# A graph-attention kernel: one-pass float32 output projection, values' bias folded into the output bias, work moved between ScalarE, VectorE and GpSimd

**Profile.** One profiled execution on the slowest core, in us unless ns is written; L12 is line 12 of the kernel. 1 busy time (PEld: TensorE's weight loads), 2 busy tenths in 40 slices (PEclk: granted clock), 3 DMA queues, 4 the chain that ended last, 5 costly groups with the idle time before them and its releaser, 6 DMA issues.

```text
span 984.8 us, 25857 instructions
## 1 busy us (share of the span) xinstructions
PE 885.3 (90%) x7184; PEld 710.7 (72%) x7184; DVE 780.4 (79%) x2264; ACT 754.2 (77%) x1829; POOL 678.6 (69%) x998
## 2 busy tenths in 40 slices
PE   6898989989999898989989898998989899898873
PEld 5576877867787687767768677776868778676653
DVE  5877896878789797887978788797878869788733
ACT  3766977879597786969879696987969788796934
POOL 2746666686766768767686876768677666867844
PEclk9899999999999999999999999999999999999986
DMA  6323131322224132222413223141322314222000
GB/s 180 99 63 90 44 87 44 94 74 70 61 69 101 43 93 57 77 72 64 101 48 87 62 72 77 59 101 53 81 68 67 82 48 101 64 70 59 22 23 22
DMA packets 56400, 70.17 MB, mean 71 GB/s; under 512 B 13488, under 2 KB 31536, under 8 KB 56368
## 3 DMA queue, kind: packets, MB, share of 16 engines
q1 hardware_dynamic: 55856, 68.73, 26.0%
q0 software_dynamic: 512, 1.05, 0.4%
HBM read 11.01 MB, written 8.39 MB: 20 GB/s over the span
## 4 chain that ended last, share of the span: by engine, by line
PE 65%; issue 12%; DVE 11%; ACT 6%; POOL 4%; SPq 1%; DMA 1%; DVEq 1%; POOLq 0%; ACTq 0%
PE pt_bank L361 16%; PE o_bank L377 12%; PE s_bank L354 10%; PE m L327 6%; PE m L329 5%; PE m L328 5%; ACT probs L596 4%; PE m L406 4%; DVE probs L742 3%; PE m L489 3%; PE m L400 3%; DVE xt_lo L722 2%; POOL probs L951 2%; DVE row_min L742 1%; DVE y L769 1%
## 5 line engine op out<-in xcount | busy, mean ns | idle before, releaser
L951 POOL TENSOR_SCALAR probs<-probs,rden 128x512 f32<-128x512 f32 x512 | 373.5, 741 | 213.0 <-DVE rden L748 207.3
L596 ACT ACTIVATE probs<-probs,row_min 128x512 f32<-128x512 f32 x512 | 369.1, 732 | 6.2 <-DVE row_min L742 6.2
L742 DVE CUSTOM_DVE_ANT_0 probs<-s_bank,mask 128x512 f32<-128x512 f32 x512 | 348.9, 682 | 14.0 <-PE s_bank L354 2.1
L361 PE MATMUL pt_bank<-ident,probs 128*128 128x128 f32 x2048 | 282.9, 277 | 33.7 <-POOL probs L951 28.6
L361 PEld LDWEIGHTS pt_bank<-ident,probs 128*128 128x128 f32 x2048 | 233.8, 142 | 61.8 <-POOL probs L951 47.5
L354 PE MATMUL s_bank<-k_stack,q_stack 96*128 96x512 f32 x512 | 209.5, 465 | 33.2 <-DVE row_min L742 27.7
L603 ACT COPY pt<-pt_bank 128x512 f32<-128x512 f32 x256 | 153.0, 598 | 85.2 <-PE pt_bank L361 84.3
L754 DVE COPY pt<-pt_bank 128x512 f32<-128x512 f32 x256 | 173.6, 678 | 26.5 <-PE pt_bank L361 26.1
L354 PEld LDWEIGHTS s_bank<-k_stack,q_stack 96*128 96x128 f32 x512 | 86.1, 191 | 92.6 <-DVE row_min L742 55.5
L377 PE MATMUL o_bank<-pt,v_cur 128*32 128x256 f32 x2048 | 126.8, 389 | 0.0
L985 POOL TENSOR_TENSOR edge<-edge,p1t 128x512 f32<-128x512 f32 x64 | 83.1, 1301 | 33.6 <-ACT p1t L613 33.6
(11 more groups left out here) (85 smaller groups left out, 1444.0 us busy)
## 6 DMA issues: line engine op xcount, KB each, us to landing
q_stack<-q_hi SPq DMA_DIRECT2D x256, 64.0 KB, 2.0
k_stack<-k_hi SPq DMA_DIRECT2D x248, 64.0 KB, 2.0
x_in<-in_x_dram SPq DMA_DIRECT2D x16, 512.0 KB, 3.4
q_stack<-q_lo SPq DMA_DIRECT2D x128, 64.0 KB, 2.0
out_dram<-z SPq DMA_DIRECT2D x16, 512.0 KB, 3.0
k_stack<-k_lo SPq DMA_DIRECT2D x120, 64.0 KB, 2.0
probs<-in_adj_dram SPq DMA_DIRECT2D x1, 1024.0 KB, 7.3
k_stack<-k_hi POOLq DMA_DIRECT2D x8, 64.0 KB, 2.6
```

The source lines that it names most:

```text
L361: mm = nc.tensor.transpose(pt_bank[:, s, kt, :], probs[:, u % RING, s, kt * P:(kt + 1) * P], ident[:, :])
L596: nc.scalar.activation(p, p, ACT.Exp, bias=row_min[:, u % RING, s:s + 1], scale=-1.0, accum_out=den[:, u % RING, s:s + 1]).then_inc(exp_do ...
L742: nc.vector.tensor_tensor_reduce(probs[:, u % RING, s, :], s_bank[:, s, :], mask0[:, 2 * place(u)[1] + s, :], 1.0, TOP, ALU.add, ALU.min, ...
L951: nc.gpsimd.tensor_scalar(p, p, rden[:, u % RING, s:s + 1], 1.0, ALU.mult, ALU.mult).then_inc(normed, 1)
```

**Starting point.**

- time, median of 3 runs: 983.36 us (982.12 to 984.65)
- the profiled execution's own time, and its span: 986.63 us, 984.8 us
- TensorE matmul (PE) busy: 885.3 us, 90%
- VectorE (DVE) busy: 780.4 us, 79%
- ScalarE (ACT) busy: 754.2 us, 77%
- GpSimd (POOL) busy: 678.6 us, 69%
- mean granted TensorE clock: 0.978 of full
- chain that ended last: PE 65%, issue 12%, DVE 11%, ACT 6%, POOL 4%

**Task.**

```python
# layer 0, per graph: 8 heads of 32
q, k, v = split(x @ Wq.T + bq), split(x @ Wk.T + bk), split(x @ Wv.T + bv)
scores = where(adj == 0, -inf, q @ k.T / sqrt(32))
out = join(softmax(scores) @ v) @ Wo.T + bo
x = layernorm(x + out)
# layer 1, per graph
h = x @ W                                  # 256 -> 128
e = leaky_relu(h @ a[0] + (h @ a[1]).T, 0.2) - 1e9 * (1 - adj)
x = layernorm(x + concat(softmax(e) @ h, h))
```

**Modification.** The output projection takes unsplit float32 operands, one `matmul` in place of three. The attention output is copied once, by ScalarE, after the unit's exponentials instead of before them; VectorE's low part is gone. ScalarE, not VectorE, copies the values out of PSUM, without a bias: `bv` times `Wo` is added to `bo` once, ahead of the loop. Exponentials run 3 units ahead. The epsilon of both norms is added by VectorE, and GpSimd subtracts the mean itself in its last pass instead of negating it first.

```diff
     SCORE_LEAD = 4
     LEAD = 3
-    EXP_LEAD = 2
+    EXP_LEAD = 3
     NORM_LEAD = 1
+    OT_STEP = 0
...
-        wo_hi = sb("wo_hi", [P, C, D], F32R)
-        wo_lo = sb("wo_lo", [P, C, D], F32R)
+        wo = sb("wo", [P, C, D])
         w1 = sb("w1", [P, C, O1 + 4])
         bias_q = sb("bias_q", [P, C])
         bias_k = sb("bias_k", [P, C])
-        bias_v = sb("bias_v", [P, D])
+        bias_v = sb("bias_v", [P, C])
...
-            sp.dma_start(bias_v[:, :], bv.partition_broadcast(P)).then_inc(s_v_bias, 16)
+            with nc.allow_non_contiguous_dma("a small constant"):
+                sp.dma_start(bias_v[:, :], bv.rearrange("(c p) -> p c", p=P)).then_inc(s_v_bias, 16)
...
                 wait(pe, pt1_done, G * quads_before + G)
                 if quad % C == 0:
                     wait(pe, v_cur_done, C * b + group + 1)
-                wait(pe, ot_lo_done, quads_before)
+                wait(pe, ot_done, quads_before)
...
                 for c in range(C):
-                    mm = three_products(m0[:, i * D:(i + 1) * D], ot_hi[:, c, rows], ot_lo[:, c, rows],
-                                        wo_hi[:, c, :], wo_lo[:, c, :], c == 0, c == C - 1)
+                    mm = nc.tensor.matmul(m0[:, i * D:(i + 1) * D], ot[:, c, rows], wo[:, c, :],
+                                          start=(c == 0), stop=(c == C - 1))
...
-            pe.wait_ge(w_lo_done, 4)
+            pe.wait_ge(w_hi_done, 4)
+            pe.wait_ge(qk_lo_done, 4)
+            pe.wait_ge(s_v_bias, 16)
+
+            for k in range(C):
+                mm = nc.tensor.matmul(m0[:, 0:D], bias_v[:, k:k + 1].broadcast_to([P, P]), wo[:, k, :],
+                                      start=(k == 0), stop=(k == C - 1))
+            mm.then_inc(bias_turned, 1)
             for g in range(SCORE_LEAD):
                 for s in range(2):
                     scores(g, g, 0, s)
+            pe.wait_ge(bias_o_done, 1)
...
+            def v_copy_out(a, half, bank):
+                wait(act, v_done, 2 * a + half + 1)
+                wait(act, v_cur_done, C * a)
+                nc.scalar.copy(v_new[:, 2 * half:2 * half + 2, :], bank[:, :].rearrange("p (t d) -> p t d", t=2)
+                               ).then_inc(v_new_done, 1)
...
-            def ot_high(b, quad):
+            def ot_copy(b, quad):
 
                 group, half = divmod(quad, C)
                 wait(act, pv_done, (U // G) * b + quad + 1)
                 if group == 0:
                     wait(act, wo_done, 2 * (b - 1) + half + 1)
-                nc.scalar.copy(ot_hi[:, group, half * HALF:(half + 1) * HALF], o_bank[:, 0:HALF]
-                               ).then_inc(ot_hi_done, 1)
+                nc.scalar.copy(ot[:, group, half * HALF:(half + 1) * HALF], o_bank[:, 0:HALF]
+                               ).then_inc(ot_done, 1)
...
-            nc.scalar.copy(wo_hi[:, :, :].rearrange("p c d -> p (c d)"), wo_turned).then_inc(w_hi_done, 1)
+            nc.scalar.copy(wo[:, :, :].rearrange("p c d -> p (c d)"), wo_turned).then_inc(w_hi_done, 1)
+            v_copy_out(0, 0, m1)
+            v_copy_out(0, 1, m2)
...
-                "q0": 7, "k0": 8, "q1": 9, "k1": 9,
+                "q0": 7, "k0": 8, "q1": 9, "k1": 9, "v0": 11, "v1": 12,
...
+                        if u == act_step["v0"]:
+                            v_copy_out(a, 0, m0)
+                        if u == act_step["v1"]:
+                            v_copy_out(a, 1, m1)
...
                         pt_copy0(g, u, b)
-                    if has_main and u % G == 0 and u > 0:
-                        ot_high(b, u // G - 1)
-                    if has_prev and u == 0:
-                        ot_high(c, U // G - 1)
                     for s in range(2):
                         if has_main and (u + EXP_LEAD < U or has_next):
                             exponential(g + EXP_LEAD, (u + EXP_LEAD) % U, s)
+                    if has_main and u % G == OT_STEP and u >= G:
+                        ot_copy(b, u // G - 1)
+                    if has_prev and u == OT_STEP:
+                        ot_copy(c, U // G - 1)
...
-            def v_add(a, half, bank):
-                wait(dve, v_done, 2 * a + half + 1)
-                wait(dve, v_cur_done, C * a)
-                nc.vector.tensor_tensor(v_new[:, 2 * half:2 * half + 2, :],
-                                        bank[:, :].rearrange("p (t d) -> p t d", t=2),
-                                        bias_v[:, None, :].broadcast_to([P, 2, D]), ALU.add).then_inc(v_new_done, 1)
...
-            def ot_low(b, quad):
-                group, half = divmod(quad, C)
-                wait(dve, ot_hi_done, (U // G) * b + quad + 1)
-                cols = slice(half * HALF, (half + 1) * HALF)
-                nc.vector.tensor_tensor(ot_lo[:, group, cols], o_bank[:, 0:HALF], ot_hi[:, group, cols].bitcast(F32),
-                                        ALU.subtract).then_inc(ot_lo_done, 1)
...
+            def add_eps(moms, half, aggregated, before, done):
+
+                rows = slice(2 * half, 2 * half + 2)
+                wait_apart(dve, dve_passed, aggregated, before + 2 * half + 2)
+                nc.vector.tensor_scalar(moms[:, rows, 1], moms[:, rows, 1], EPS, None, ALU.add).then_inc(done, 1)
...
+                add_eps(moments, half, moments_done, 4 * b, eps_done)
...
+                add_eps(moments2, half, moments2_done, 4 * c, eps2_done)
...
-            dve.wait_ge(w_hi_done, 4)
-            nc.vector.tensor_tensor(wo_lo[:, :, :].rearrange("p c d -> p (c d)"), wo_turned,
-                                    wo_hi[:, :, :].bitcast(F32).rearrange("p c d -> p (c d)"), ALU.subtract
-                                    ).then_inc(w_lo_done, 1)
-            dve.wait_ge(s_v_bias, 16)
-            v_add(0, 0, m1)
-            v_add(0, 1, m2)
+            dve.wait_ge(s_o_bias, 16)
+            dve.wait_ge(bias_turned, 1)
+            nc.vector.tensor_tensor(bias_o[:, :], bias_o[:, :], m0[:, 0:D], ALU.add).then_inc(bias_o_done, 1)
...
-                        if u == dve_step["v0"]:
-                            v_add(a, 0, m0)
-                        if u == dve_step["v1"]:
-                            v_add(a, 1, m1)
...
-                    if has_main and u % G == 0 and u > 0:
-                        ot_low(b, u // G - 1)
-                    if has_prev and u == 0:
-                        ot_low(c, U // G - 1)
...
-            def inverse_deviation(norm, moms, rows, small, before):
-
-                nc.gpsimd.tensor_scalar(neg_mean[:, norm, rows], moms[:, rows, 0], -1.0, 1.0, ALU.mult, ALU.mult
-                                        ).then_inc(small, 1)
-                nc.gpsimd.tensor_scalar(var_eps[:, norm, rows], moms[:, rows, 1], EPS, 1.0, ALU.add, ALU.mult
-                                        ).then_inc(small, 1)
-                wait(pool, small, before + 2)
-                nc.gpsimd.tensor_tensor(rstd[:, norm, rows], var_eps[:, norm, rows], neg_half[:, rows], ALU.pow
-                                        ).then_inc(small, 1)
+            def inverse_deviation(norm, moms, rows, done):
+
+                nc.gpsimd.tensor_tensor(rstd[:, norm, rows], moms[:, rows, 1], neg_half[:, rows], ALU.pow
+                                        ).then_inc(done, 1)
 
             def first_norm(c, half):
                 rows = slice(2 * half, 2 * half + 2)
-                wait_apart(pool, pool_passed, moments_done, 4 * c + 2 * half + 2)
-                inverse_deviation(0, moments, rows, norm_small, 6 * c + 3 * half)
+                wait_apart(pool, pool_passed, eps_done, 2 * c + half + 1)
+                inverse_deviation(0, moments, rows, rstd_done)
                 wait(pool, z_left_done, 4 * c - 2 + 2 * half)
-                wait_apart(pool, pool_passed, norm_small, 6 * c + 3 * half + 3)
+                wait_apart(pool, pool_passed, rstd_done, 2 * c + half + 1)
                 for t in (2 * half, 2 * half + 1):
-                    nc.gpsimd.tensor_scalar(x1[:, t, :], y[:, t, :], neg_mean[:, 0, t:t + 1], rstd[:, 0, t:t + 1],
-                                            ALU.add, ALU.mult).then_inc(x1_done, 1)
+                    nc.gpsimd.tensor_scalar(x1[:, t, :], y[:, t, :], moments[:, t, 0:1], rstd[:, 0, t:t + 1],
+                                            ALU.subtract, ALU.mult).then_inc(x1_done, 1)
...
-            pool.wait_ge(s_o_bias, 16)
+            pool.wait_ge(bias_o_done, 1)
```

More of the change, by code:

```diff
@@ L98, in gat_kernel @@
         pt = sb("pt", [P, 2 * G, T, HALF])
-        ot_hi = sb("ot_hi", [P, C, N], F32R)
-        ot_lo = sb("ot_lo", [P, C, N], F32R)
+        ot = sb("ot", [P, C, N])
         y = sb("y", [P, T, D])
@@ L105, in gat_kernel @@
         moments = sb("moments", [P, T, 2])
-        neg_mean = sb("neg_mean", [P, 2, T])
-        var_eps = sb("var_eps", [P, 2, T])
         rstd = sb("rstd", [P, 2, T])
@@ L147, in gat_kernel @@
         s_v_bias = sem("s_v_bias")
+        bias_turned = sem("bias_turned")
```

(28 more changed lines are left out.)

**Estimate beforehand.** Per graph TensorE and ScalarE bound 31.0 us, VectorE the next 13.6; plus 0.35 TensorE work, less about 0.7 waits, and about 0.5 less around VectorE's stretch: 0.8 us, times 16, about 13 us. Forecast 970 us, range 950 to 992.

**Effect.** Run time went up by 0.76%.

The changed kernel takes 990.44 us (989.99 to 992.14) against 983.86 us (982.12 to 984.65) before: ratio 1.0076, 95% interval 1.0057 to 1.0095, so about 0.8% slower.

The account below looks back on a forecast made before the run.

Parts of the forecast that it names:

- The step that failed: In the chain before the norms, GpSimd loses eight operations of 191 ns, 1.5 us in each graph.
- The gain: Over a whole graph, 0.8 us less, times 16, about 13 us.
- The third exponential ahead: On VectorE, it keeps the engine from waiting for sums; no size of its own given.
- The one-pass projection: TensorE gains 0.7 us a graph, half in the full stretch; VectorE loses four ot_lo of 420 ns.
- the price of the projection: On TensorE, a 256-column float32 product costs about 0.45 us, three of float32r 0.36.
- The way to a slower end: In the 31.0 us stretch, ScalarE gets 1.2 us more, becomes the limit; graph 0.7 us longer, 995 us; slower 0.20.
- Three epsilon additions: In the VectorE stretch, they nearly eat the saving of the one ot_lo there.

**Why the prediction was wrong.**

**Main cause.** The change made GpSimd subtract the mean and multiply in one instruction, in place of adding a mean negated beforehand. The instruction takes 1216 ns for 128x256 float32, where the one with an addition takes 548 ns. With the negated mean and its addition put back, and all else as changed, the kernel took 941.9 us against 990.4. With the subtraction alone put into the kernel before, that one went from 986.1 to 1052.0 us. With the subtraction alone exchanged for an addition of the same operand in the changed kernel (which then no longer computes the norm) it took 947.8. So the subtraction cost 43 to 49 us by these medians, 46 to 52 by the ratios to the kernel before measured beside each, and it hid a gain of 38 to 44 us by the rest of the change; the two make the small loss of 0.8%. That the time still fell within the forecast range is luck: a cost left out and a gain put too low nearly cancel.

**The step that failed.** The prediction said that GpSimd loses eight operations of 191 ns, 1.5 us in each graph. It did lose them. But it took the last pass as unchanged because its shape was, and that pass went up by 0.668 us eight times, 5.3 us in each graph. The net was 3.8 us more, on the engine that had 11.96 us of work in a stage of 14.70. The profile before showed a subtraction on GpSimd only in `tensor_tensor`, where it cost 1301 ns for 128x512 elements and an addition 1278; no row of it showed one in `tensor_scalar`. So there was no price for the new instruction, and this was to be named as an unknown.

**Why a slack engine set the time.** GpSimd was busy 69% of the span before. But its work bunches: in GpSimd's list three of the four norm halves stand in units 0 to 4, and each stands ahead of a `normalize` that TensorE's transposes need. In that stage of a graph its work rose from 11.96 to 13.63 us and the stage, on average, from 14.82 to 15.82 us, while with the negated mean added it is 13.93. The passes of the third and fourth half fall into units 4 to 8: 14.41 us in place of 13.42. TensorE's transposes waited for `normalize` 38.5 us in all in the changed kernel, 11.1 with the negated mean added; 28.6 in the kernel before, 68.1 there with the subtraction.

**A second, smaller cost of the same wait.** Behind some of TensorE's waits for GpSimd its clock is halved. In the changed kernel, windows of 2 us:

```profile
436.00:438.00 2.00, 0.00 (x0) 0.00 (x0) 1.92 (x6) 0.29 (x2) 2.00 (x3) 0.96 0.00 0
438.00:440.00 2.00, 1.74 (x8) 1.57 (x8) 0.12 (x2) 0.59 (x2) 1.76 (x4) 0.50 0.00 0
```

and its chain of waits right there:

```profile
438.26 1.97 PE pt_bank L362 x8
440.23 2.37 PE o_bank L378 x32
...
443.70 0.87 PE pt_bank L362 x8
```

Eight transposes took 1.97 us at the low clock and 0.87 us at the full one. This does not follow every wait. From 140 to 910 us the changed kernel has fourteen waits of 2.43 us at this place, one in each graph, and the low clock came behind six of them. The kernel before has waits of 1.75 us there, and it came behind three of fourteen; with the subtraction in the kernel before they are 3.1 us, and it came behind all twelve from 215 to 900 us. Each time the clock stayed low for about 3.4 us, in three of the twelve for 6.8. In the kernel with the negated mean added no wait there reaches 1.3 us up to 885 us, and the clock stays at 1.00 from 60 to 885 us; in that stretch it is 0.99 in the changed kernel and in the kernel before, 0.96 in the latter with the subtraction. An estimate: 3.4 us at half the clock lose at most 1.7, so the seven low stretches of the changed kernel up to 885 us lose at most 12 of the 43 to 49 us. The waits are the larger part.

**The gain was mis-sized.** The prediction summed 0.8 us a graph, 13 us in all, for the rest of the change; it measured 44. Most of that lies in units 0 to 8 of a graph (14.82 to 13.93 us and 14.77 to 13.42, with the negated mean added), for which the prediction had 0.5 us in all. The third exponential ahead was named without a price of its own, though the reciprocals' wait for the exponentials stood in the profile before with 65.3 us. Against the kernel with the negated mean added, the same kernel with two ahead took 965.0 us, 23.2 us more. The third one ahead ends the idle time of VectorE's reciprocals (50.7 us with two ahead, none with three); that the masks behind them in VectorE's list then come earlier is the likely way, not shown step by step. The one-pass projection was counted as a loss on TensorE and a relief on VectorE; with three products and the low part back the kernel took 954.3 us, 12.4 us more, and VectorE waited 71.3 us for the high part. That wait was 35.5 us in the kernel before, where the high part was made ahead of the exponentials, so how much of the 12.4 us is due to the later copy stays open. Some 9 us are left for the other parts, the values' copies by ScalarE (a loss, below) among them; parts of this kind need not add up.

**Right: the price of the projection.** A float32 product of 256 columns was put at 0.45 us against 0.36 for three of float32r. The chain of waits of the kernel after has two products, four records, as:

```profile
474.61 0.86 PE m L387 x4
```

That is 0.43 each, and six float32r products, at 0.12, are 0.7. TensorE does get longer, and the whole still gains: what VectorE loses outweighs it. The Trainium skill, page "FP8 and Floating Point Precision", section "TensorE Precision Notes", has true float32 as four passes through the array. It gives no number for float32r; if that is one pass, the trace's 0.43 to 0.12, a ratio of 3.6, is near to it.

**Right, and of the size said: ScalarE.** The way to a slower end was that ScalarE, nearly full for 31 us, gets the values' copies and makes each graph 0.7 us longer. With these copies on VectorE the kernel took 980.3 us in place of 990.4 (13 us by the ratios), and units 12 to 16 shrank from 13.86 to 12.89 us; the products that reuse the values' bank had waited 13.7 us for the copies. It is a true cost of the change, but about a quarter of the subtraction's or less, and alone it does not make the kernel slower: with these copies and the projection as changed, and the negated mean added, it took 941.9 us.

**Put too low: epsilon.** Three epsilon additions were said nearly to eat the one `ot_lo` in VectorE's stretch. An addition took 333 ns on average, so three are 1.0 us against 0.42 us saved. VectorE's work in the two windows over units 0 to 4 is nevertheless the same, 13.20 us and 13.24 before, because the cuts fall otherwise in its list: the window after holds eight masks, the one before nine, at about 0.7 us each.

**What to carry to other kernels.**

A fused instruction is priced by its operation as well as by its shape: before two operations are folded into one by a sign, look for a row with that operation in that instruction on that engine, and if none exists run it alone. A price from another instruction does not do: in `tensor_tensor` the subtraction cost what an addition does. Judge an engine's slack in the stage that receives the work, by the window's busy time against its length, not by its share of the span. When a large change moves the time little, undo its parts singly: here a gain of about 44 us and a loss of about 50 lay under a change of less than 1%.

**What the runs showed of the hardware that was not expected.**

- On GpSimd `tensor_scalar` over 128x256 float32 takes 1216 ns as subtract, multiply and 548 ns as add, multiply; each from either tile of scalars (`moments`, `neg_mean`). The multiply, multiply form over 512 elements takes 744 ns. `tensor_tensor` over 128x512 takes 1301 ns as subtract and 1278 as add, so the slow case is the pair in `tensor_scalar`, not subtraction as such. The Trainium skill, page "GPSIMD Engine Reference", section "4.1 Engine selection", says of GpSimd's elementwise add, multiply and maximum that "1-input is roughly line-rate", and does not name subtraction. Two forms of one shape differ by 2.2 times here, so the sentence cannot be carried over to the subtracting form. Whether the order, other operations or other sizes matter was not run.
- An added operation did not cost time. The kernel with the negation (four more GpSimd operations of 193 ns in each graph) took 941.9 us, the one that adds the mean unnegated 947.8 us, on the same chip. In the traces the stages differ by at most 0.08 us; the profiled executions took 945.7 and 947.7 us. Why the one with less work is slower stays open.
- Idle times of one length did not always have the same effect on TensorE's granted clock: behind fourteen waits of 2.43 us it fell to 0.50 six times, behind fourteen of 1.75 us three times, and behind twelve of 3.1 us each time, somewhere between 1 us before the work began again and 2 us after. It stayed low for about 3.4 us, three times for 6.8, and eight transposes took up to 1.97 us in place of 0.87.
